# Routed experts: the second-layer sums of a unit taken one step later on ScalarE and VectorE

### What is the reference?

```python
top_w, top_i = jax.lax.top_k(logits, K)          # K = 2 of E = 8
gw = jax.nn.softmax(top_w, axis=-1).astype(xf.dtype)
combine = (gw[:, :, None] * jax.nn.one_hot(top_i, E, dtype=xf.dtype)).sum(axis=1)
for e in range(E):
    h = jax.nn.gelu(xf @ w1[e] + b1[e], approximate=False)
    out = out + combine[:, e:e + 1] * (h @ w2[e] + b2[e])
```

### What does the change do?

On ScalarE the low sum is taken for the unit four behind instead of three, and stands in front of the gelus of its step; it no longer asks for a value of the bias table. On VectorE the output is for the unit four behind instead of three. `steps` learns of parts without a table value.

```diff
--- before.py
+++ after.py
@@ -64,16 +64,16 @@
 
 
 
-    most = max(lag for lag, _ in parts)
+    most = max(part[0] for part in parts)
 
     first = unroll * (1 + -(-max(0, most - 1) // unroll)) if unroll > 2 else 2 * -(-(most + 1) // 2)
     loops = max(0, (count - first) // unroll)
 
     def straight(s):
-        for lag, part in parts:
+        for lag, part, *plain in parts:
             u = s - lag
             if 0 <= u < count:
-                part(u, u // unroll, u % unroll, *(table(u, 1) if table else ()))
+                part(u, u // unroll, u % unroll, *(table(u, 1) if table and not plain else ()))
 
     if loops < 2:
         for s in range(count + most):
@@ -84,12 +84,12 @@
     with engine.Fori(0, loops) as i:
         known = {}
         for k in range(unroll):
-            for lag, part in parts:
+            for lag, part, *plain in parts:
                 c = (k - lag) % unroll
                 h = i + (first + k - lag - c) // unroll
-                if table and k - lag not in known:
+                if table and not plain and k - lag not in known:
                     known[k - lag] = table(i * unroll + (first + k - lag), 1)[0]
-                part(h * unroll + c, h, c, *([known[k - lag]] if table else ()))
+                part(h * unroll + c, h, c, *([known[k - lag]] if table and not plain else ()))
     for s in range(first + loops * unroll, count + most):
         straight(s)
 
@@ -970,7 +970,7 @@
                                              ACT.Gelu, scale=INV1, bias=B1T[:, bass.ds(b1_at + b, 1)])
                     ins.then_inc(s["gelu_done"], 1)
 
-                def routed_low(u, h, k, _):
+                def routed_low(u, h, k):
                     m = layer * UNITS + u
                     act.wait_ge(s["ro_ready"], m + 1)
                     act.wait_ge(s["dst_ready"], m + 1)
@@ -982,7 +982,7 @@
 
                 act.wait_ge(s["table_ready"], layer + 1)
                 act.wait_ge(s["hl_ready"], (layer + 1) * NA)
-                steps(act, UNITS, RING, [(0, routed_gelu), (3, routed_low)],
+                steps(act, UNITS, RING, [(4, routed_low, "no table"), (0, routed_gelu)],
                       table_values(mybir.EngineType.Activation, UB, HB))
 
 
@@ -1840,7 +1840,7 @@
                                                        ALU.mult, ALU.add)
                     ins.then_inc(s["out_done"], 1)
 
-                steps(dve, UNITS, RING, [(3, routed_out), (1, routed_dest), (1, routed_split)])
+                steps(dve, UNITS, RING, [(4, routed_out), (1, routed_dest), (1, routed_split)])
 
 
                 if layer:
```

### Where does the old version spend its time?

One profiled execution on the slowest core, in us unless ns is written; L12 is line 12 of the kernel. 1 busy time (PEld: TensorE's weight loads), 2 busy tenths in 40 slices (PEclk: granted clock), 3 DMA queues, 4 the chain that ended last, 5 costly groups with the idle time before them and its releaser, 6 DMA issues.

```text
span 735.0 us, 14583 instructions
## 1 busy us (share of the span) xinstructions
PE 514.0 (70%) x3817; PEld 366.2 (50%) x3818; DVE 564.7 (77%) x1307; ACT 465.3 (63%) x937; POOL 363.8 (50%) x376
## 2 busy tenths in 40 slices
PE   1376725564469799999991678854597989999930
PEld 0132225563324347878771466744243468778820
DVE  4988677878597857999993477886789659989945
ACT  1289998993345449888880557745544478888820
POOL 4033103233677763666774122136787626667760
PEclk9999969876569999999997778978688999999985
DMA  8700000000011343434323110001112424444319
GB/s 277 195 0 0 1 0 1 0 1 15 31 51 44 85 106 67 92 88 97 86 69 137 67 58 0 1 15 34 48 44 77 106 52 89 90 92 90 83 54 332
DMA packets 95048, 51.07 MB, mean 69 GB/s; under 512 B 76026, under 2 KB 84180, under 8 KB 94996
## 3 DMA queue, kind: packets, MB, share of 16 engines
q1 hardware_dynamic: 85908, 31.67, 18.0%
q0 software_dynamic: 9088, 18.76, 8.1%
HBM read 16.27 MB, written 23.90 MB: 55 GB/s over the span
## 4 chain that ended last, share of the span: by engine, by line
PE 34%; DVE 23%; issue 14%; ACT 14%; POOL 8%; DMA 4%; ACTq 1%; DVEq 1%; SPq 0%; POOLq 0%
POOL expert_results L734 5%; PE PC L1248 4%; PE PC L1044 4%; ACT SC L969 4%; PE PC L1200 2%; POOL routed_rows L678 2%; PE PC L1201 2%; DMA RR<-expert_results 2%; PE PC L1202 2%; DVE BN L1268 2%; ACT big L979 2%; PE PA L1230 2%; DVE big L1473 1%; PE PA L1232 1%; PE PA L1231 1%
## 5 line engine op out<-in xcount | busy, mean ns | idle before, releaser
L734 POOL DMA_INDIRECT expert_results<-RR,DG x156 | 160.7, 1030 | 90.8 <-issue 47.9
L678 POOL DMA_INDIRECT routed_rows<-big,SLQ x128 | 137.5, 1074 | 56.0 <-issue 45.3
L1248 PE MATMUL PC<-W,big 128*128 x624 | 116.2, 273 | 14.7 <-DVE big L1827 11.1
L969 ACT ACTIVATE SC<-PA,B1T,scl 128x256 f32<-128x256 f32 x208 | 100.5, 571 | 26.1 <-PE PA L1232 24.5
L1827 DVE SCALAR_TENSOR_TENSOR big<-SC,scl,big 128x1024 f16<-128x1024 f32 x78 | 100.2, 1285 | 2.8
L1250 PE MATMUL PC<-W,big 128*128 x468 | 85.7, 219 | 0.0
L1248 PEld LDWEIGHTS PC<-W,big 128*128 128x128 f16 x624 | 57.5, 97 | 36.9 <-issue 32.4
L1044 PE MATMUL PC<-QW,big 128*128 128x128 f32 x256 | 42.5, 343 | 42.7 <-DVE big L1473 28.0
L625 POOL TENSOR_TENSOR RS<-VA,halfneg 128x4 f32<-128x4 f32 x24 | 28.0, 1167 | 85.4 <-DVE VA L1507 85.3
L1824 DVE TENSOR_SCALAR big<-SC,scl 128x1024 f16<-128x1024 f32 x78 | 59.9, 768 | 5.7 <-ACT SC L969 5.7
L1838 DVE SCALAR_TENSOR_TENSOR RR<-PC,DG,big 128x128 f32<-128x128 f32 x156 | 47.5, 346 | 21.1 <-ACT big L979 18.7
(11 more groups left out here) (279 smaller groups left out, 1314.5 us busy)
## 6 DMA issues: line engine op xcount, KB each, us to landing
RR<-expert_results SPq DMA_DIRECT2D x16, 512.0 KB, 4.4
routed_rows<-pad_zeros SPq DMA_DIRECT2D x23, 128.0 KB, 2.8
expert_results<-RR,DG POOLq DMA_INDIRECT x156
X<-n_L_attn_a_hidden_states SPq DMA_DIRECT2D x2, 1024.0 KB, 6.7
big<-in_L_ffn_w SPq DMA_DIRECT2D x1, 2048.0 KB, 9.1
routed_rows<-big,SLQ POOLq DMA_INDIRECT x128, 2.4
out_x<-X SPq DMA_DIRECT2D x8, 256.0 KB, 5.5
big<-routed_rows SPq DMA_TRANSPOSE x78
```

The lines of the kernel that those rows point to most:

```text
L678: pool.indirect_dma_start(routed, bass.IndirectOffsetOnAxis(ap=SLQ[:, slot, t, c:c + 1], axis=0), XHL[:, slot, t, c, :].bitcast(I32), None ...
L734: pool.indirect_dma_start(results, bass.IndirectOffsetOnAxis(ap=DG[:, k, r, 0:1], axis=0), YT[:, k, r, :], None).then_inc(result_stored[k] ...
L969: ins = act.activation(HF[:, k % 3, b * RU:(b + 1) * RU], up_out(k, b), ACT.Gelu, scale=INV1, bias=B1T[:, bass.ds(b1_at + b, 1)])
L1248: last = pe.matmul(both, hh, W2[:, :, at], start=(b == 0), stop=(b == HB - 1))
```

### How fast was the old version?

| what | before |
|---|---|
| median of three runs | 734.84 us (734.62 to 738.46) |
| the profiled execution: time / span | 736.85 us / 735.0 us |
| granted TensorE clock, mean | 0.882 |
| busy: PE / DVE / ACT / POOL | 514.0 / 564.7 / 465.3 / 363.8 us |
| share of the chain that ended last: PE / DVE / issue / ACT / POOL | 34 / 23 / 14 / 14 / 8 % |
| the two stores of results (L734), 156 of them | 160.7 us busy, 1030 ns each |

### What did the forecast say?

GpSimd, issuing 39 units at 2.80 us (109.2 us), was taken to bound each layer, leaving about 2 us to be had; 1.4 us counted in each of two layers, 2.8 in all, gave 732.0 us, range 727.5 to 735.5.

### What happened to the run time?

New time over old: 0.9886, so faster.

The changed kernel took 726.77 us (723.81 to 733.12) beside 736.16 us for the kernel before; the ratio of the two kernels is put at 0.9886, with a 95% interval of 0.9841 to 0.9931 (the two medians alone would give 0.9873). That is about 8.4 us less (5.1 to 11.7). The profiled execution took 724.84 us, with a span of 722.7 us and a mean granted clock of 0.881. The four executions of the changed kernel took longer where the granted clock was lower (723.81 us at 0.885, 733.12 us at 0.860).

A forecast was written before the change was run, and what follows sets the result against it.

The forecast's parts named there:

- the same sequence of activations: ScalarE, routed stage: the change moves no activation, only drops the low sum's unused table value and its register load.
- VectorE's waits for the low sum and TensorE's waits for a split mostly go: Routed stage, layer 0: VectorE's 7.5 us in 20 waits stop, TensorE's 4.0 us of waiting for splits should mostly go.
- a floor of 2.80 us per unit on GpSimd: GpSimd's stores, layer 0: 39 units of 2.80 us are 109.2 us, ending at 393.5 us against 395.68 us.
- capped the gain at about 2 us a layer: End of each layer: GpSimd's stores leave about 2 us to be had; 1.4 us counted in each of two layers.
- the prediction's worry: Output behind a split reaches GpSimd a split later where VectorE is backlogged, about 2 us per layer at fill and drain.
- The strongest way to the other side: Outputs reach GpSimd a split later, about 2 us per layer, nothing won: 739 us; slower by over 0.5% had chance 0.07.

### Why the direction was right and the size wrong

The forecast was 732.0 us, 2.8 us below the kernel before, and a change within 0.5% was called likeliest (0.53). Measured were about 8.4 us, 1.1%; faster by over 0.5%, which is what came, had been given 0.40.

**The main cause.** The gain is one of order on VectorE alone. Before, VectorE stood at the output of unit u, waiting for ScalarE's low sum, while the split of unit u+2 lay ready behind it. With the output one step later the split goes first and the low sum has time to arrive. With VectorE's order alone changed the kernel took 0.9873 of the time before (interval 0.9835 to 0.9910), as much as the whole change (0.9886). With ScalarE's part alone it took 1.0037. From the first split to the last, a layer goes from 109.7 to 101.8 us.

The Trainium skill, page "PSUM — Partial Sum Buffer", section "Engine vs sequencer instructions", says that ScalarE, VectorE and GpSimd queues are strict FIFO. The trace agrees: VectorE sat idle for 1.95 us in front of the first output (283.73 us, until the low sum), although a split, which the changed kernel runs at 282.03 us, stood behind it in its queue.

**ScalarE.** The prediction said that four behind and in front of the gelus is the same sequence of activations as three behind and after them, and that only a register load goes. That was right: its part alone brought nothing.

**Whose waits go.** The prediction said that VectorE's waits for the low sum and TensorE's waits for a split mostly go. That was right: over both layers VectorE's fell from 18.7 us in 38 waits to 6.3 us in 9, TensorE's for a split from 11.1 to 0.2 us. (TensorE's waits for outputs rose from 0.3 to 4.3 us.)

**The step that failed: a floor of 2.80 us per unit on GpSimd.** The prediction read 2.80 us per unit of two stores from a late stretch of the old kernel, where GpSimd had work queued. It took them for what a unit costs there, so that 39 units would need 109.2 us, and capped the gain at about 2 us a layer, of which it counted 1.4. In the changed kernel the 39 units went from the end of the first output (284.61 us) to the last store (390.58 us) in 106.0 us, 2.72 us each, and from the first split to the last store a layer became 5.4 us shorter. With half of GpSimd's stores left out of the old kernel, the splits still took 109.6 us, GpSimd sat idle for about 1.9 us of each unit, and the time fell only by 0.76%, which is the drain (2.45 us in each layer): GpSimd had not set the old kernel's pace. And in the changed kernel GpSimd works through its early units in 2.67 us, as its timeline shows:

```profile
306.81 0.96 POOL L734 DMA_INDIRECT expert_results<-RR,DG  x1 [0.47 <-issue]
308.07 0.96 POOL L734 DMA_INDIRECT expert_results<-RR,DG  x1 [0.30 <-issue]
309.48 0.96 POOL L734 DMA_INDIRECT expert_results<-RR,DG  x1 [0.45 <-issue]
```

From 306.81 to 309.48 us is one unit: a store takes 0.96 us, and the pauses are 0.30 us within a unit and some 0.46 between units. Even this is VectorE's pace and not GpSimd's own: the store at 309.48 us starts 0.80 us after the end of its output (308.08 us, 0.60 long). In the drain, with no split left, the last stores start 1.26 us apart, 2.52 us a unit:

```profile
389.32 0.95 POOL L734 DMA_INDIRECT expert_results<-RR,DG  x1 [0.30 <-issue]
390.58 0.96 POOL L734 DMA_INDIRECT expert_results<-RR,DG  x1 [0.30 <-issue]
```

The 2.80 us were VectorE's pace too. In the stretch that the prediction used the old kernel's splits also come 2.80 us apart (from 376.37 to 384.77 us, three units), and there it is the stores that are longer, 1.01 to 1.21 us, while every pause is 0.30 or 0.31. These are GpSimd's and VectorE's timelines of the old kernel:

```profile
375.42 1.02 POOL L734 DMA_INDIRECT expert_results<-RR,DG  x1 [0.30 <-issue]
376.74 1.21 POOL L734 DMA_INDIRECT expert_results<-RR,DG  x1 [0.30 <-DVE RR L1838]
...
374.32 1.28 DVE L1827 SCALAR_TENSOR_TENSOR big<-SC,scl,big 128x1024 f16<-128x1024 f32 x1
...
376.37 0.74 DVE L1824 TENSOR_SCALAR big<-SC,scl 128x1024 f16<-128x1024 f32 x1
```

The first store ends 0.84 us after the split's second operation (376.44 and 375.60 us), the second store 0.84 us after the next split's first operation (377.95 and 377.11 us). Over both layers 58 of the old kernel's 62 stores longer than 0.98 us end 0.80 to 0.86 us after one of these two operations does. So the prediction took for GpSimd's own cost a stretch in which the split was holding GpSimd up; with VectorE's steps shorter, GpSimd's became shorter too.

**A term that was left out: the start.** The second and third splits of each layer were 4.61 us apart before and are 2.06 apart now. The first four steps together went from 12.12 to 9.28 us, 2.84 us; the other 34 gave 4.95 us (2.87 to 2.72 us each) in layer 0. This is not a separate fix. With only the first output moved behind its split, the wait came back at the next output (the third and fourth splits 4.92 us apart), and the time was 1.0000 of before.

**What was given back.** The drain from the last split to the last store grew from 8.3 to 10.8 us, because GpSimd now has more work left when the others finish: in layer 0 its last store starts 5.0 us after the end of the last output, before 3.2 us. This is the part of the prediction's worry (results reaching GpSimd later) that came true: 2.5 us a layer, less than the 7.9 won.

**The strongest way to the other side** that the prediction named was the output reaching GpSimd a split later, with nothing won between, for 739 us. The delay does show in the drain, but the splits won three times as much.

**What holds the changed kernel now.** From 331.24 to 365.43 us SyncE starts thirteen unit loads back to back, 2.85 us each, on the chain that ended last; TensorE then waits for a load, 0.8 us in two waits. While the splits come every 2.68 us, the lead of the loads (how far they run ahead of TensorE) shrinks, and the last ten steps of layer 0 stretch to as much as 3.45 us. With half of the changed kernel's stores left out the early steps were 2.57 us, the lead was gone sooner (from the seventeenth step of layer 0 on, up to 3.75 us), and the splits of a layer took no less time, 103.1 and 102.7 us. In layer 1 of that run the chain goes over the loads from 602 to 634 us; in its layer 0 it does not, and TensorE's only wait for a load is 0.6 us. That fits the loads as the next limit of the splits and speaks against the stores; no run shortened the loads themselves, so it is not shown outright.

### What carries over to other kernels?

On an engine that works its queue in order, put first the part whose producer has long finished, and the part that waits for the latest producer behind it; a lag more costs a buffer's slack and, here, a longer drain. Look for idle time that the next instruction in the queue could have filled, not for the busiest engine. Before you take an engine's pace in a backlogged stretch as a floor, compare it with the pace of the other engines there: where they are equal, one may be holding the other up. Test it by taking half of its work away.

### What did the runs show of the hardware?

GpSimd's result stores and some of VectorE's instructions hold each other up. In the routed stages of the changed kernel the small copy has a median of 352 ns and the split's first operation (a tensor_scalar from f32 to f16) 827 ns; before, when VectorE's order left gaps, they were 160 and 747 ns. With half the stores left out of the changed kernel the copy's median is 157 ns. A copy of the changed kernel that is lengthened ends with the store that it meets:

```profile
305.39 0.95 POOL L734 DMA_INDIRECT expert_results<-RR,DG  x1 [0.30 <-issue]
```

The copy that started at 305.94 us and took 0.38 us ends at 306.32, this store at 306.34; all 50 copies of over 0.20 us end within 0.05 us of the end of a store. The other way round, a store that meets the split ends some 0.83 us after the operation that it met, and takes up to 1.73 us for it. The split's second operation, with two tensors as inputs, stays at 1.28 us throughout, also where it starts just behind a store (306.88 and 306.81 us), though stores that start while it runs are lengthened.

The Trainium skill, page "SBUF — State Buffer", section "Who interferes with whom", says that a copy or a tensor_scalar of VectorE can run in a two-port mode, that it then contends with GpSimd, and that the one that issues first has the shared ports for its whole instruction while the other is blocked. The trace agrees in the ends: the copy waits for the store's, the store for the tensor_scalar's. That these ran in a two-port mode, no row shows.
